# Graph network, last layer: x's product inside the scatter's loop, three partial sums turned into one bank

### What does this kernel compute?

```python
msgs = edge_val[:, None] * x[edge_dst]                      # dst is sorted, src is not
h1 = segment_sum(msgs, edge_src, num_segments=n)
degree = segment_sum(edge_val, edge_src, num_segments=n)
h1 = h1 / (degree[:, None] + 1e-06)
h = concatenate([x, h1], axis=1) @ W                        # W: 256 x 128
x = layernorm(x + h)
```

### What does the change do?

x's product with the first half of W leaves the tail: each of the 49 iterations of the scatter's loop turns one block of X, copies it out of the bank, multiplies it by W's first half and adds the product to X in place. Bank 5 serves this, so that the merged result keeps bank 4 alone, and a merge waits for the copy of the batch just before. In the tail TensorE turns the rows of the three tables and accumulates them in one bank, in place of VectorE's sum; the division by the degree moves behind the product, into one operation per block that scales and adds x. ScalarE's copies out of the banks are issued two groups ahead of the norm, the turned sums have three buffers, the products two pairs of banks. The first group's three tables are loaded each as its own last scatter has landed, in that order.

```diff
...
@@ -169,9 +168,9 @@
         XT_in = [space[:, (2 + n) * UNIT * P:(3 + n) * UNIT * P] for n in range(2)]
         HD = [space[:, (4 + h) * UNIT * P:(5 + h) * UNIT * P] for h in range(4)]
         Y = [in_space((8 + n) * UNIT * P, UNIT, P) for n in range(4)]
-        T_end, TX, A_end, B_end = (acc[:, (1 + n) * SPAN:(2 + n) * SPAN].rearrange("p (a b) -> p a b", b=P)
-                                   for n in range(4))
-        XT_end, HT_end = (acc[:, (5 + n) * SPAN:(6 + n) * SPAN] for n in range(2))
+        A_end, B_end = (acc[:, (1 + n) * SPAN:(2 + n) * SPAN].rearrange("p (a b) -> p a b", b=P) for n in range(2))
+        HT_end = [acc[:, (3 + n) * SPAN:(4 + n) * SPAN] for n in range(3)]
+        T_block, XT_block = (acc[:, 6 * SPAN + n * P:6 * SPAN + (n + 1) * P] for n in range(2))
         repeats = dst_low[:, 0:CHUNKS]
         low_bits, high_bits = src_low[:, 0:CHUNKS], space[:, 4 * HALF * P:4 * HALF * P + CHUNKS]
         minus_b0 = sb("minus_b0", [P, P])
...
@@ -527,18 +525,19 @@
                     load_last(i, b)
 
 
-            for j in range(TABLES):
-                sp.wait_ge(scattered[j], 16 * len(range(j, STEPS * BATCH, TABLES)))
-            def load_sums(g):
+            def load_sums(g, t):
+                rows = sums_d[t][0:NODES, :].rearrange("(b p) d -> p b d", p=P)
+                sp.dma_start(SG[g % 2][:, t, :].rearrange("p (a b) -> p a b", b=P),
+                             rows[:, g * GROUP:(g + 1) * GROUP, :]).then_inc(sums_in[g % 2], 16)
+
+            for t in sorted(range(TABLES), key=lambda t: -((STEPS * BATCH - 1 - t) % TABLES)):
+                sp.wait_ge(scattered[t], 16 * len(range(t, STEPS * BATCH, TABLES)))
+                load_sums(0, t)
+            for g in range(1, GROUPS):
                 if g >= 2:
-                    sp.wait_ge(sums_used, g - 1)
+                    sp.wait_ge(turned[4], BLOCKS + g - 1)
                 for t in range(TABLES):
-                    rows = sums_d[t][0:NODES, :].rearrange("(b p) d -> p b d", p=P)
-                    sp.dma_start(SG[g % 2][:, t, :].rearrange("p (a b) -> p a b", b=P),
-                                 rows[:, g * GROUP:(g + 1) * GROUP, :]).then_inc(sums_in[g % 2], 16)
-
-            for g in range(GROUPS):
-                load_sums(g)
+                    load_sums(g, t)
             for b in range(2):
                 sp.wait_ge(out_stored[b], 16 * len(range(b, GROUPS, 2)))
 
@@ -863,28 +862,35 @@
                 nc.scalar.copy(RX[par][:], rowI[:, ds(i * 2 * HALF + (b * HALF + q * BATCH), BATCH)])
                 nc.scalar.copy(R[par][:], blocks_of(bank(at), P, BATCH)).then_inc(r_ready, 1)
 
+            def block_turned(n):
+
+                act.wait_ge(turned[4], n + 1)
+                nc.scalar.copy(XT_block, bank(5)[:, 0:P]).then_inc(acc_set[4], 1)
+
             def last_iteration(i, start):
                 for s in range(4):
                     t = i * 4 + s
                     weigh(i, s % 2, s // 2, t, s % 2, 2 + s % 2)
                     if s == 0:
                         if not start:
-                            evacuate_r(i - 1, 1, 1, t - 1, 1, 5)
+                            evacuate_r(i - 1, 1, 1, t - 1, 1, 4)
                     else:
-                        evacuate_r(i, (s - 1) % 2, (s - 1) // 2, t - 1, (s - 1) % 2, 4 + (s - 1) % 2)
+                        evacuate_r(i, (s - 1) % 2, (s - 1) // 2, t - 1, (s - 1) % 2, 4)
+                    if s == 1:
+                        block_turned(i - MIXED // 4)
 
             for n in range(MIXED + LAG + 1):
                 mlp_step(n)
             last_iteration(MIXED // 4, True)
             with act.Fori(MIXED // 4 + 1, ITERATIONS) as i:
                 last_iteration(i, False)
-            evacuate_r(ITERATIONS - 1, 1, 1, STEPS - 1, 1, 5)
+            evacuate_r(ITERATIONS - 1, 1, 1, STEPS - 1, 1, 4)
 
             def evacuate_last(g):
-                act.wait_ge(turned[4], g + 1)
-                act.wait_ge(product[4], g)
-                nc.scalar.copy(XT_end, bank(2, 2)[:, 0:SPAN])
-                nc.scalar.copy(HT_end, bank(4, 2)[:, 0:SPAN]).then_inc(acc_set[4], 1)
+                act.wait_ge(turned[4], BLOCKS + g + 1)
+                if g >= 3:
+                    act.wait_ge(product[4], BLOCKS + g - 2)
+                nc.scalar.copy(HT_end[g % 3], bank(2 + 2 * (g % 2), 2)[:, 0:SPAN]).then_inc(acc_set[4], 1)
 
             def finish(g):
                 rows = (A_end, B_end)[g % 2]
@@ -894,10 +900,11 @@
                               ).then_inc(out_stored[g % 2], 16)
 
             evacuate_last(0)
-            for g in range(GROUPS - 1):
-                evacuate_last(g + 1)
+            evacuate_last(1)
+            for g in range(GROUPS):
+                if g + 2 < GROUPS:
+                    evacuate_last(g + 2)
                 finish(g)
-            finish(GROUPS - 1)
 
 
         @block.vector
...
@@ -1387,39 +1391,42 @@
                                         along(srcF[:, ds(i * 2 * HALF + s * BATCH, BATCH)]), ALU.is_equal
                                         ).then_inc(l_eq, 1)
 
+            def take_block(n):
+
+                dve.sem_inc(gate["dve"], 1)
+                nc.vector.tensor_copy(T_block, x_block(n)).then_inc(tx_ready, 1)
+
+            def block_product(n):
+
+                dve.wait_ge(product[4], n + 1)
+                dve.sem_inc(gate["dve"], 1)
+                nc.vector.tensor_tensor(x_block(n), x_block(n), bank(5)[:, P:2 * P], ALU.add).then_inc(product_read[4], 1)
+
+            dve.wait_ge(t_stored[3], 16 * UNITS)
             with dve.Fori(MIXED // 4, ITERATIONS) as i:
+                take_block(i - MIXED // 4)
                 for s in range(4):
                     last_spread(i, s, i * 4 + s, s % 2)
-
-            def mean_rows(g):
-
-                dve.wait_ge(sums_in[g % 2], (g // 2 + 1) * (16 * TABLES))
-                nc.vector.tensor_reduce(S1, SG[g % 2].rearrange("p t n -> p n t"), axis=AX.X, op=ALU.add
-                                        ).then_inc(sums_used, 1)
-                dve.wait_ge(sums_used, g + 1)
-                dve.wait_ge(turned[4], g)
-                dve.sem_inc(gate["dve"], 1)
-                nc.vector.tensor_copy(T_end, x_group(g))
-                nc.vector.tensor_tensor(TX[:], blocks_of(S1), along(per_degree[:, ds(g * GROUP, GROUP)]), ALU.mult
-                                        ).then_inc(tx_ready, 1)
-                dve.wait_ge(tx_ready, g + 1)
+                block_product(i - MIXED // 4)
+            dve.wait_ge(product_read[4], BLOCKS)
 
             def result(g):
-                dve.wait_ge(product[4], g + 1)
+                dve.wait_ge(product[4], BLOCKS + g + 1)
                 if g >= 2:
                     dve.wait_ge(out_stored[g % 2], g // 2 * 16)
                 rows = (A_end, B_end)[g % 2]
-                nc.vector.tensor_tensor(rows[:], D, x_group(g), ALU.add).then_inc(product_read[4], 1)
-                dve.wait_ge(product_read[4], g + 1)
+                for j in range(GROUP):
+                    n = g * GROUP + j
+                    last = nc.vector.scalar_tensor_tensor(rows[:, j, :], bank(6 * (g % 2), 2)[:, j * P:(j + 1) * P],
+                                                          per_degree[:, n:n + 1], X[:, n, :], ALU.mult, ALU.add)
+                last.then_inc(product_read[4], 1)
+                dve.wait_ge(product_read[4], BLOCKS + g + 1)
                 if g >= 1:
                     dve.wait_ge(shift_ready[5], g)
                 statistics(5, rows[:], 0, True)
 
-            mean_rows(0)
-            for g in range(GROUPS - 1):
-                mean_rows(g + 1)
+            for g in range(GROUPS):
                 result(g)
-            result(GROUPS - 1)
 
 
         @block.tensor
@@ -1748,11 +1755,23 @@
                 pe.wait_ge(m_ready, t + 1)
                 pe.wait_ge(l_eq, t + 1)
                 if not (type(t) is int and t < 2):
-                    pe.wait_ge(r_ready, t if type(t) is int and t < MIXED else t - 1)
+                    pe.wait_ge(r_ready, t)
                 for j in range(BATCH):
                     last = mm(bank(at)[:, j * P:(j + 1) * P], ET[par][:, j, :], Mw[par][:, j, :],
                               start=True, stop=True)
                 last.then_inc(r_product, 1)
+
+            def turn_block(n):
+
+                pe.wait_ge(tx_ready, n + 1)
+                if not (type(n) is int and n == 0):
+                    pe.wait_ge(product_read[4], n)
+                nc.tensor.transpose(bank(5)[:, 0:P], T_block, ident[:]).then_inc(turned[4], 1)
+
+            def block_product(n):
+
+                pe.wait_ge(acc_set[4], n + 1)
+                mm(bank(5)[:, P:2 * P], XT_block, WL[:, 0, :], start=True, stop=True).then_inc(product[4], 1)
 
             def last_iteration(i, start, end):
                 for s in range(4):
@@ -1763,7 +1782,11 @@
                         last_bc(i + 1, 0, 0, t + 1)
                     last_rows(i, s // 2, s % 2, t, s % 2, 2 + s % 2)
```

(45 more changed lines are left out.)

### What did one profiled run look like?

The page is one execution under the profiler, slowest core; times in us unless marked ns, Lnnn a source line. Parts: engine busy times, 40 slices in busy tenths (PEclk is TensorE's granted clock), DMA queues, the critical chain, the costliest instruction groups (busy, mean ns, idle before and its releaser), DMA issues.

```text
span 6073.7 us, 84560 instructions
## 1 busy us (share of the span) xinstructions
PE 3893.0 (64%) x19716; PEld 3156.1 (52%) x19716; DVE 2965.1 (49%) x6798; ACT 1055.5 (17%) x3224; POOL 4467.5 (74%) x4182
## 2 busy tenths in 40 slices
PE   3344334666656555555557999999876666666664
PEld 3333334566656543333346777777654444444443
DVE  6555556555555555555565555555651111111114
ACT  2222223100000010000003111111352222222222
POOL 7777776677777767777774777777358888888884
PEclk7556666656565666555568999999975555555557
DMA  5222122212111222221224555555245555555555
GB/s 161 52 53 53 52 53 60 53 52 52 51 52 52 59 59 53 53 53 53 53 60 126 158 158 157 158 157 157 69 72 70 72 72 70 70 70 72 72 70 104
DMA packets 553910, 484.96 MB, mean 80 GB/s; under 512 B 101177, under 2 KB 480441, under 8 KB 553858
## 3 DMA queue, kind: packets, MB, share of 16 engines
q0 software_dynamic: 226304, 272.90, 23.7%
q1 hardware_dynamic: 321170, 208.24, 12.0%
q10 hardware_dynamic: 6384, 3.21, 0.2%
HBM read 399.56 MB, written 84.39 MB: 80 GB/s over the span
## 4 chain that ended last, share of the span: by engine, by line
DMA 34%; POOL 27%; PE 16%; issue 15%; DVE 3%; ACT 3%; ACTq 1%; DVEq 0%; POOLq 0%; SPq 0%
POOL space L562 23%; DMA sums<-R,RX 17%; DMA space<-table,IX 8%; PE ps L1490 8%; DMA space<-table_p,IX 4%; DMA space<-in_x,IX 4%; POOL sums L601 4%; ACT space L649 2%; PE ps L1627 1%; PE ps L1636 1%; PE ps L1617 1%; DVE acc L1027 1%; PE ps L1668 1%; PE ps L1679 1%; PE ps L1610 1%
## 5 line engine op out<-in xcount | busy, mean ns | idle before, releaser
L562 POOL DMA_INDIRECT space<-table,IX x1664 | 1584.0, 952 | 574.9 <-issue 513.2
L1490 PE MATMUL ps<-space 128*128 128x128 f32 x4992 | 1140.3, 421 | 1088.2 <-ACT space L649 556.5
L1490 PEld LDWEIGHTS ps<-space 128*128 128x128 f32 x4992 | 1066.1, 324 | 1156.7 <-issue 864.0
L601 POOL DMA_INDIRECT sums<-R,RX x832 | 1294.5, 1556 | 389.0 <-issue 173.5
L1027 DVE TENSOR_TENSOR acc<-acc,ps 128x128 f32 x2496 | 715.9, 287 | 897.1 <-PE ps L1490 638.7
L562 POOL DMA_INDIRECT space<-table_p,IX x832 | 787.4, 946 | 310.6 <-issue 246.8
L562 POOL DMA_INDIRECT space<-in_x,IX x832 | 789.1, 948 | 258.7 <-issue 252.3
L1753 PE MATMUL ps<-Mw,ET 128*128 128x128 f32 x1664 | 420.8, 433 | 474.0 <-ACT Mw L854 469.9
L1386 DVE TENSOR_TENSOR ET<-ps,srcF 128x512 f32<-128x512 f32 x196 | 135.5, 691 | 1113.2 <-PE ps L1753 1113.2
L1753 PEld LDWEIGHTS ps<-Mw,ET 128*128 128x128 f32 x1664 | 362.3, 321 | 531.2 <-ACT Mw L854 398.2
L627 ACT COPY IX<-srcI 128x8 int32 (+1 forms) x418 | 81.3, 195 | 2718.4 <-DMA space<-table,IX 1978.2
(11 more groups left out here) (214 smaller groups left out, 5136.7 us busy)
## 6 DMA issues: line engine op xcount, KB each, us to landing
space<-in_edge_attr_t SPq DMA_DIRECT2D x104, 512.0 KB
space<-table_q SPq DMA_DIRECT2D x832, 64.0 KB
space<-table_x SPq DMA_DIRECT2D x832, 64.0 KB, 2.0
space<-table,IX POOLq DMA_INDIRECT x1664, 2.5
space<-in_x,IX POOLq DMA_INDIRECT x832
space<-table_p,IX POOLq DMA_INDIRECT x832
sums<-R,RX POOLq DMA_INDIRECT x832, 3.3
sums<-zeros SPq DMA_DIRECT2D x30, 320.0 KB
```

The costliest lines, as they stand in the source:

```text
L562: pool.indirect_dma_start(G[b][:, j, :], None, table, bass.IndirectOffsetOnAxis(ap=IX[b][:, j:j + 1].bitcast(u32), axis=0),).then_inc(gath ...
L601: pool.indirect_dma_start(sums_d[table], bass.IndirectOffsetOnAxis(ap=RX[q % 2][:, j:j + 1].bitcast(u32), axis=0), R[q % 2][:, j, :], None ...
L1490: last = mm(bank(2 * b, 2)[:, j * P:(j + 1) * P], rows[:, j, :], O[b][:, j, :], start=True, stop=True)
```

### What were the times without the change?

| | |
|---|---|
| time, median of 3 (range) | 6073.89 us (6073.89 to 6078.21) |
| profiled execution: time, span | 6075.51 us, 6073.7 us |
| busy: PE, PEld | 3893.0 us (64%), 3156.1 us (52%) |
| busy: DVE, ACT, POOL | 2965.1 us (49%), 1055.5 us (17%), 4467.5 us (74%) |
| scatter of the last layer (L601), 832 issues | 1294.5 us busy, 1556 ns each, 389.0 us idle before them |

### What was predicted before the run?

GpSimd was taken to bound the loop, its length unchanged, and the pair of output buffers the tail: first result at 6005, six periods of 6.3, 2.0 and 10.6 us give 6055.5; predicted 6056 us, range 6047 to 6067.

### What happened to the run time?

New time over old: 0.9979, so close to no change.

The changed kernel takes 6065.12 us (median of 17, 6060.83 to 6068.97); the kernel before, run beside it on the same chip, 6078.18 us (17 runs, 6071.93 to 6082.57). The ratio is 0.9979 (95% interval 0.9973 to 0.9985): 13 us, 0.21%, faster. The interval goes from 0.15% to 0.27%, so it is not decided whether the gain is over 0.2%.

The account below looks back on a forecast made before the run.

Parts of the forecast that it names:

- The loop: Scatter's loop: GpSimd sets the pace at 7.42 us a batch; TensorE's and ScalarE's 6.5 us in series fit, length kept.
- The first result: Start of the tail: group 0's loads landed at an estimated 5995, about 10 us of turns and product, first result at 6005.
- the 21 turns of a group: TensorE in the tail: 21 turns more a group, some 5.3 us, at 12.4 us over 49.
- The last part: End of the tail, after the last result: 2.0 and 10.6 us to the end of the span.
- the distance between the results: Tail: a result every 6.3 us, six periods, in place of VectorE's 8.55 us.
- the two output buffers: Tail's next limit: 2.0 us, 7.2 us to the store's issue, 3.4 us to the end: 12.6 us for two groups.
- The forecast of the slower side: Loop: single bank and extra steps delay copies to GpSimd 0.15 us in about 196 batches, 29 us, 6085 us; slower 0.06.

### Why was the prediction right, and which term was too small?

The prediction was that the scatter's loop keeps its length, that the tail after the last scatter gets some 18 us shorter because VectorE loses the sum of the three tables, a copy and a multiplication, and that the time ends at 6056 us, in a range of 6047 to 6067. Measured: 6065.12 us against 6078.18 us beside it, 13 us faster. The time lies 9 us above the forecast: 5.3 us of that are the tail, and some 4 us are no step of the forecast, which started from 6073.89 us for the kernel before.

The main cause of the outcome is the tail: from the start of the last scatter's issue to the end it took 85.7 us before and 72.8 us after, 12.9 us less, which accounts for the difference. VectorE had set its pace, a result every 8.55 us with hardly a gap. The change takes 4.9 us a group from VectorE (3.23 us for the sum, 0.63 for the copy, 1.08 for the multiplication) and gives 0.8 us back (1.90 us for scaling and adding in place of 1.09). From first to last result the tail went from 50.0 us to 43.1. The first result comes 17.2 us after the last scatter's issue in place of 24.0, now that x's turn, copy and product are gone from the tail and two of the first group's three loads start early.

The loop: right. TensorE got 17 us more work in 590 us and the loop had one result bank instead of two, yet GpSimd issued 318 scatters in 590 us before and after, and the loop from a fixed scatter to the last took 1533.13 us before and 1533.61 us after. GpSimd sets its pace, and the rest of the loop has room.

The first result: right in the sum, with luck in its parts. 17.0 us after the last scatter's issue were forecast (6005 less 5987.96), 17.2 measured. But the first turn began 8.5 us after that issue, where the loads were forecast to land after 7.0, and turns, copies and product took 8.7 us, where about 10 were forecast: the 21 turns of a group, priced at 5.3 us, took 2.9 on average (20.2 us for seven groups). The last part, from the last result to the end, was forecast at 12.6 us and took 12.5.

The term that was too small is the distance between the results: six periods of 6.3 us, 37.8 us, were forecast, 43.1 us measured. The forecast took the two output buffers alone as the next limit (result, statistics, norm, store of 3.4 us, twice in turn) and left out that the loads run beside the stores on the same DMA engines. Loads of 9.6 MB run over the first 44 us of the tail, and they cost twice. The second result came 9.2 us after the first, 2.9 more than the period: its products stand behind the turn of group 2, whose load, of 7.1 us, could start only when the first group's buffer was free. And the second store took 7.7 us amid the loads where it takes 3.0 alone, so that the fourth result came 16.9 us after the second, 4.3 more than two periods. Behind the fourth, 2.0 us were won back: the sixth came 12.2 us after it and the seventh 4.7 us after that, where two periods and one were forecast. With the loads of five groups cut to a third and all else the same, first to last result took 37.4 us and no store more than 3.3 us: the forecast's period, 6.2 us. With a third output buffer and the loads in full it took 37.3 us, though a store still took 7.9 us. So the 5.3 us need both, loads that hold up turns and stores, and only two output buffers to take up the delay. With a third load buffer the second result came 4.7 us after the first, but first to last result lost only 3.1 us (39.9 us), as the third result waited 6.2 us for a store of 5.9 us. The price of a store amid loads stood in the trace of the kernel before: three of its seven took 6.6 to 7.1 us, unnoticed, as nothing waited for them; the forecast took the last one, which ran alone.

The Trainium skill (Trainium Kernel Development and Optimization, Key Constraints) says that DMAs issued from different engines' queues all run on the same 16 DMA engines and interleave; this case's trace agrees, with ScalarE's stores at 7.7 us beside SyncE's loads and 3.0 us without.

What the parts are worth one by one: with VectorE's sum put back beside TensorE's, the tail grew by 2.8 us and VectorE again set the pace, at 7.57 us. With the first group's loads behind the last scatter, the first result came 1.9 us later and the tail grew by 4.0 us in the trace, though the time hardly moved (0.9982 of the time before against 0.9979). With x's turn, copy and product put back into the tail, the first result came 4.1 us later, but the tail grew by only 1.0 us and the ratio was 0.9978: so the part of the change that the loop's extra work pays for, x's product, gains about 1 us as things stand, no more than one trace may differ from another by chance (the first result alone came 1.4 us later in the run with a third output buffer, which does not touch it). These three add up to 7.8 us, not to 12.9, and some of them may hide behind others; the copy and the multiplication that left VectorE, and ScalarE's copies being issued two groups ahead, were not tried alone. Of the 6.9 us that first to last result lost, 2.7 go with the sum, by the run with the sum put back; that the other 4.2 are the copy and the multiplication is argued from their durations, not shown.

The forecast of the slower side, that the single bank and the block's steps would delay the copies to GpSimd by 0.15 us a batch, did not come about: 0.48 us over the whole loop.

### What carries over to other kernels?

When the engine that sets a stage's pace is relieved, price the next limit with all the traffic that will then run together: a store's time measured while the DMA engines are quiet is too short for a stage whose loads run at the same time. Look for that price among the operations that nothing waits for yet; here the trace of the kernel before had it (6.6 to 7.1 us against the 3.4 that were used). A buffer count that was enough at the old pace is part of that limit; here a third output buffer was worth more (4.0 us of the tail) than moving x's product into the loop (1.0 us), by one trace each. And a gain at the start of a pipelined stage counts only as far as the end waits for the start: 4.1 us there were 1.0 us at the end.

### What did the runs show of the hardware that was not expected?

A store of 448 KB that lands 3.0 us after its issue took 7.7 us beside loads, while the DMA engines moved 274 GB/s in all, and up to 8.1 us in other runs.

The last scatter landed later where loads had been started beside it: the chain of waits has 3.25 us from its issue to the load behind it before, and after

```profile
5992.60 4.50 DMA sums<-R,RX
5997.12 3.85 DMA space<-sums
```

With all loads started behind its landing it took 3.18 us again. So part of what loading early gains is given back there.

TensorE's clock rose over turns alone. Through 13 us without work the granted clock stood at 0.50, its lower level (1.2 GHz). After 22.1 us without work in all, 21 turns took 3.97 us at a mean of 0.62, with nothing but turns in that stretch; the next one, 21 turns and the start of a product, shows 1.00, the upper level (2.4 GHz), and its turns took 2.51 us. Windows of the kernel after:

```profile
6001.10:6005.10 4.00, 3.97 (x21) 3.74 (x21) 0.00 (x0) 0.00 (x0) 0.00 (x0) 0.62 1.14 277
6005.60:6008.20 2.60, 2.56 (x23) 2.57 (x24) 0.00 (x0) 0.44 (x2) 0.00 (x0) 1.00 0.76 219
```

The Trainium skill (TensorE: Matmul & The Clock Gate, PE-mode transpose) says that full clock doesn't engage for transpose-mode, beside times measured with bf16; this trace, with fp32, does not agree, by the 1.00 after turns alone.
